# One order per engine through four batches of attention and mixture of experts

## The diff under test

The stages and the hardware loop go. A table of all the work of four batches, with a duration and predecessors for each piece, is run through a list scheduler when the kernel is built: it gives one fixed order for each engine and a bank for each unit of TensorE. Maxima, exponent and preparation units take a pair of the six ring banks, all other units one of banks 4 and 5. Feed-forward units have buffers and an accumulator of their own, so that they may stand among the attention of any batch; the key operand has two buffers, the exponent tiles three in place of four. The products of ones are gone, and the expert weights are stored to DRAM and read back by DMA, one row to 64 partitions. Cut to its core:

```diff
-NPT = 4
+NPT, NRV, NHB, NWB = 3, 3, 4, 4
-POST_AT, PREP_AT, LEAD_AT = ...
-ORDER = attention_order()
-PLACE = {u: n % 3 for n, u in enumerate(RING)}
+def work():
+    W = {}
+    ...
+                put(("oevac", b, w, g), "act", 0.62, (("pv", b, w, g, len(PV_STEPS[w]) - 1), 0.2), turn("oT", m - 1))
+    ...
+            put(("up", b, u), "pe", 0.69, ("xle", b, w), ("wlow", 0), used, unit("dn", m - NHB))
+            put(("relu", b, u), "act", 0.62, (("up", b, u), 0.2))
+            put(("sq", b, u), "act", 0.65, ("relu", b, u))
+            if not is_shared(u):
+                ...
+                put(("bc", b, routed_of(u)), "sp", 1.2, (("cst", b, w), 1.7), ...)
+                put(("had", b, u), "dve", 0.72, ("sq", b, u), (("bc", b, routed_of(u)), 2.2))
+            put(("dn", b, u), "pe", 0.87, ("sq" if is_shared(u) else "had", b, u), ...)
+    ...
+NBANK, SINGLES = 6, (4, 5)
+BANKS = {"max": 2, "exp": 2, "fill": 2, "up": 1, "mT": 1, "oT": 1, "aT": 1, "proj": 1, "xT": 1, "logits": 1, "cT": 1, "yT": 1}
+STARTUP, PERIOD = 40.0, 163.0
+OFF = {"att0": 0.0, "att1": 51.0, "ffn0": 184.0, "ffn1": 210.0, "prep": -71.0, "post": -52.0, "max": -50.0}
+UNIT_T = 4.6
+AHEAD = {"pe": 0.1, "dve": 0.0, "act": 0.1, "pool": 0.9, "sp": 0.0}
+def plan():
+    ...
+    while left:
+        could = {}
+        for kind, names in lines.items():
+            ...
+            at = max([free[eng]] + [done[n] + lag for n, lag in needs])
+            ...
+            could.setdefault(eng, []).append((at, due(name), name, spot))
+        for eng, c in could.items():
+            limit = max(min(x[0] for x in c), free[eng]) + AHEAD[eng]
+            pick = min((x for x in c if x[0] <= limit), key=lambda x: (x[1], x[0], str(x[2])))
+        ...
+    return order, place, behind, number, start, done
+ORDER, PLACE, BEHIND, NUMBER, _, _ = plan()
...
-        PT = sb("PT", [P, NPT, G, WIN])
+        RV = sb("RV", [P, NRV, WIN])
+        H = sb("H", [P, NHB, WIN])
+        OT = sb("OT", [P, NW, WIN])
+        WB = sb("WB", [P, NWB, WIN])
+        KA = sb("KA", [P, 2, NPAIR, NS], bf16)
+        TLG = sb("TLG", [P, 2, NT, NH])
-        om = ctx.enter_context(nc.psum_tensor("om", [P, 2, WIN], f32))
-        misc, opsum = om[:, 0, :], om[:, 1, :]
+        sums_ps = ctx.enter_context(nc.psum_tensor("sums_ps", [P, 2, WIN], f32))
+        opsum, dsum = sums_ps[:, 0, :], sums_ps[:, 1, :]
+        Cd = nc.dram_tensor("combine", [NW, NE, WIN], f32, kind="Internal").ap()
...
+            def broadcast(b, r):
+                n = b * ROUTED + r
+                if r % 16 == 0:
+                    sp.wait_ge(s_cst[r // 16], 16 * b + 16)
+                if n >= NWB:
+                    sp.wait_ge(s_had, n - NWB + 1)
+                for e in range(2):
+                    sp.dma_start(WB[HALF * e:HALF * e + HALF, n % NWB, :],
+                                 Cd[r // 16, 2 * (r % 16) + e].partition_broadcast(HALF)).then_inc(s_wb[n % NWB], 16)
+            for kind, b, *k in ORDER["sp"]:
+                ...
-            def filler(bank, n):
-                for _ in range(n):
-                    pe.matmul(bank, dense[:, 0:P], dense[:, :], start=True, stop=True)
-                            pe.matmul(st[:, 2 + routed % 2, :], exp_sel[:, k, :], CT[:, WIN * w:WIN * w + WIN],
-                                      start=True, stop=True).then_inc(s_bc, 1)
...
+            for kind, b, *k in ORDER["pe"]:
+                if kind == "fill":
+                    fill(b, *k)
+                elif kind == "max":
+                    max_unit(b, *k)
+                ...
-            batches(pe, body)
...
-                        dve.tensor_tensor(H[:, u % 4, :], V[:, u % 4, :], st[:, 2 + routed % 2, :], ALU.mult).then_inc(s_h, 1)
+                dve.tensor_tensor(H[:, m % NHB, :], RV[:, m % NRV, :], WB[:, r % NWB, :], ALU.mult).then_inc(s_had, 1)
```

More of the change, by code:

```diff
@@ L89 @@
 pos_pv, PVN = numbering(PV_STEPS)
-POST_STEPS = ["norm", "aT", "proj", "stats", "stats2", "apply", "xT", "logits", "score", "pairs", "groups", "groups2",
-              "experts", "experts2", "weights", "parts", "cT"]
+NPT, NRV, NHB, NWB = 3, 3, 4, 4
 UNITS = NW * NCH
-LAG = 3
-Y0_AT = NCH + LAG + 3
+ROUTED = NW * 16
 CHUNKS = [16, 17] + list(range(16))
-POST_AT = {}
-for _v, _step in zip((0, 2, 3, 4, 5, 6, 8, 10, 11, 12, 13, 14, 15, 16, 16, 17, 18), POST_STEPS):
-    POST_AT.setdefault(_v, []).append(_step)
@@ L104 @@
[L104 to L123, removed]
@@ L126 @@
[L126 to L130, removed]
@@ L155 @@
[L155 to L255, removed]
-                done["oevac", w, g] = free["act"]
-                turns.append((w, g))
-        elif kind == "exp":
-            w, g, n = exps.pop(0)
-            RING.append(("exp", pos_exp(w, g, n)))
-            done[RING[-1]] = run(("exp", w, g, n), start, 512 * col + (0.3 if EXP_UNITS[w][n][0] // 2 == w else 0.15), "act", 0.95)
-        else:
-            step = post.pop(0)
-            pe, rest, dve = POST_TIME[step]
-            order.append(("post", 0, 0, step))
-            last_post = start
-            streamed.append((start + pe, full_rows("post", 0, step)))
-            if pe:
-                free["pe"] = start + pe
-                start = free["pe"]
-            if dve:
-                free["dve"] = max(free["dve"], start) + dve
-                done["post"] = free["dve"] + rest - dve
-            else:
-                done["post"] = start + rest
-            if step in MISC_STEPS:
-                free["misc"] = done["post"]
-    return order
@@ L306, with unit_of, routed_of, is_shared @@
-MISC = misc_order()
-MISCN = len(MISC)
+FILLS = "xkqvlts"
+PIECES = len(PART_PAIRS)
+def unit_of(r):
+    return NCH * (r // 16) + 2 + r % 16
+def routed_of(u):
+    return 16 * (u // NCH) + u % NCH - 2
+def is_shared(u):
+    return CHUNKS[u % NCH] >= 16
+def pv_number(b, w, g, k):
+    return b * PVN + pos_pv(w, g, k)
+def step_of_exp(w, n):
+    return [x[0] for x in PV_STEPS[w]].index(EXP_UNITS[w][n][0])
+PVS = [(w, g, k) for w in range(NW) for g in range(NG) for k in range(len(PV_STEPS[w]))]
@@ new lines, with due @@
+UNIT_T = 4.6
+AHEAD = {"pe": 0.1, "dve": 0.0, "act": 0.1, "pool": 0.9, "sp": 0.0}
+ATTEND = ("max", "red", "mfin", "split", "mT", "mcopy", "rows", "exp", "expa", "pv", "oevac", "oT", "ocopy", "td", "et", "tailw")
+FFN = ("up", "relu", "sq", "bc", "had", "dn")
+FINISH = ("devac", "yT", "fin", "yst")
+PREP = ("xload", "stats1", "aggr1", "rstd1", "apply1", "fill", "evac", "tails", "sums", "ksplit", "qsplit", "prod", "kst", "kld", "qst",
+        "qld", "xres", "whigh", "wlow")
+def due(name):
+    kind, b = name[:2]
+    at = STARTUP + PERIOD * b
+    if kind in PREP:
+        return at + OFF["prep"] if b else -20.0
+    if kind in ATTEND:
+        w = name[2]
+        span = OFF["att1"] if w == 0 else PERIOD - OFF["att1"]
+        g = name[3] if len(name) > 3 else NG
+        at += (OFF["att1"] if w else 0.0) + span * g / NG
+        if len(name) > 4:
+            units = MAX_UNITS if kind in ("max", "red") else PV_STEPS if kind == "pv" else EXP_UNITS
+            at += span / NG * name[4] / len(units[w])
+        return at + (OFF["max"] if kind in ("max", "red") else 0.0 if len(name) > 4 else -20.0)
+    if kind in FFN:
+        w, n = divmod(name[2] if kind != "bc" else unit_of(name[2]), NCH)
+        return at + OFF[f"ffn{w}"] + n * UNIT_T - (2.0 if kind in ("dn", "had") else 0.0)
+    if kind in FINISH:
+        return at + OFF[f"ffn{name[2]}"] + NCH * UNIT_T
+    return at + (PERIOD if name[2] else OFF["att1"]) + OFF["post"]
@@ new lines, in plan @@
+def plan():
+    W = work()
+    lines, number = {}, {}
+    for name in W:
+        number[name] = len(lines.setdefault(name[0], []))
+        lines[name[0]].append(name)
+    heads = {kind: 0 for kind in lines}
+    done, start, free = {}, {}, {"pe": 0.0, "dve": 0.0, "act": 0.0, "pool": 0.0, "sp": 0.0}
+    order = {e: [] for e in free}
+    held, place, behind = [None] * NBANK, {}, {}
+    rows, left = 128, len(W)
+    while left:
+        could = {}
+        for kind, names in lines.items():
+            if heads[kind] == len(names):
+                continue
+            name = names[heads[kind]]
+            eng, us, needs = W[name]
+            if any(n not in done for n, _ in needs):
+                continue
+            at = max([free[eng]] + [done[n] + lag for n, lag in needs])
+            spot = None
+            if kind in BANKS:
+                when = []
+                for unit in held:
+                    end = (FREED_BY[unit[0]],) + unit[1:] if unit else None
+                    when.append(0.0 if unit is None else done[end] + 0.12 if end in done else 1e9)
+                if BANKS[kind] == 2:
+                    t, _, spot = min((max(when[j:j + 2]), -min(when[j:j + 2]), j) for j in range(0, NBANK, 2))
+                else:
+                    t, _, spot = min((max(when[j], at), -when[j ^ 1], j) for j in SINGLES)
+                if t > 1e8:
+                    continue
```

(246 more changed lines are left out.)

1232 lines of the change are left out of this document (495 added, 737 removed).

## What the kernel has to compute

```python
x = x + attn(layernorm(x))        # x: 4 batches x 1024 tokens x 128
x = x + moe(layernorm(x))

def attn(x):                      # 16 heads of 8
    q, k, v = split(x @ W_attn.T)
    K, V = sums of k, v over the sets [i*L, (i+1)*L - 1], L = 4, 8, ... 1024   # 511 sets
    logits = q @ K.T / sqrt(8), kept where t >= the set's last token
    tail = q . (sum of k over t's own unfinished block of four) / sqrt(8)
    att = softmax(concat(logits, tail))
    return (att[:-1] @ V + att[-1] * V_tail) @ W_proj.T

def moe(x):                       # 32 experts of 64, 2 shared blocks of 128
    scores = sigmoid(x @ gate_w.T)
    combine = 2.5 * normalized scores of the top 6 experts, out of the best 4 of 8 groups
    h = relu(x @ up_w.T)**2 * combine
    return h @ down_w + relu(x @ shared_up_w.T)**2 @ shared_down_w.T
```

## The kernel as it stood

| what | value |
|---|---|
| median of 3 runs | 755.75 us (745.4 to 757.9) |
| the profiled execution, its span | 755.39 us, 753.6 us |
| mean granted TensorE clock | 0.952 of full speed |
| instructions | 12810 |
| the chain that ended last | PE 57%, DVE 16%, issue 9%, ACT 7%, DMA 5% |
| DMA | 25.15 MB, mean 33 GB/s |

### One profiled run, no edit

How to read it: one execution, slowest core, us unless ns; L and a number is a source line. 1 busy time by engine, 2 the same in 40 slices (tenths; PEclk the granted TensorE clock), 3 DMA queues, 4 the chain that set the end, 5 groups by cost and what they waited for, 6 DMA issues and landing times.

```text
span 753.6 us, 12810 instructions
## 1 busy us (share of the span) xinstructions
PE 622.0 (83%) x3892; PEld 294.0 (39%) x3892; DVE 444.1 (59%) x1099; ACT 401.9 (53%) x579; POOL 118.8 (16%) x288
## 2 busy tenths in 40 slices
PE   3539788898987777799987878789896988879897
PEld 1313332454633223364643333245462422326453
DVE  2836876457554787357743687545754578724732
ACT  1305356766633446766642535676663344575664
POOL 2301212222000211215000121222200021120000
PEclk9759999999999999999998999999998999999999
DMA  6441000000451000000355000000046100000000
GB/s 198 117 114 28 2 3 2 1 1 22 126 86 47 2 3 2 2 1 0 83 101 95 3 2 3 2 0 1 22 92 100 35 2 3 2 2 1 0 15 14
DMA packets 23792, 25.15 MB, mean 33 GB/s; under 512 B 4168, under 2 KB 21768, under 8 KB 22440
## 3 DMA queue, kind: packets, MB, share of 16 engines
q1 hardware_dynamic: 23720, 24.26, 14.3%
HBM read 17.05 MB, written 6.82 MB: 32 GB/s over the span
## 4 chain that ended last, share of the span: by engine, by line
PE 57%; DVE 16%; issue 9%; ACT 7%; DMA 5%; SPq 3%; POOL 1%; DVEq 1%; ACTq 0%; POOLq 0%
PE om L1095 13%; PE ring L1073 11%; PE om L1029 9%; DVE MXR L1207 9%; ACT PT L796 4%; PE ring L935 4%; DMA QA<-q_parts 4%; PE ring L1081 3%; PE ring L879 3%; PE ring L976 2%; PE ring L1013 2%; PE om L922 2%; PE ring L970 2%; PE ring L1008 2%; SPq L556 1%
## 5 line engine op out<-in xcount | busy, mean ns | idle before, releaser
L1207 DVE TENSOR_REDUCE MXR<-ring 128x4 f32<-128x1024 f32 (+2 forms) x192 | 178.2, 952 | 101.7 <-PE ring L976 95.6
L796 ACT ACTIVATE PT<-ring 128x1024 f32<-128x1024 f32 x160 | 158.3, 1024 | 132.6 <-PE ring L1013 132.4
L1351 DVE TENSOR_TENSOR PT<-PT,ring 128x512 f32<-128x512 f32 x128 | 87.8, 686 | 108.0 <-ACT PT L832 103.4
L1095 PE MATMUL om<-PT,wdown 128*128 128x512 f32 x288 | 147.3, 599 | 0.0
L826 ACT ACTIVATE PT<-ring 128x512 f32<-128x512 f32 x144 | 85.9, 597 | 83.0 <-PE ring L1073 78.8
L1029 PE MATMUL om<-PT,VA 128*32 128x512 f32 (+1 forms) x768 | 90.0, 547 | 16.6 <-ACT PT L796 16.0
L1073 PE MATMUL ring<-XH,WUH 128*128 128x512 f32 x144 | 97.0, 673 | 0.0
L832 ACT ACTIVATE PT<-PT 128x512 f32<-128x512 f32 x128 | 80.8, 631 | 11.1 <-DVE PT L1351 1.2
L935 PE MATMUL ring<-dense 128*128 128x512 bf16 x132 | 44.8, 447 | 26.6 <-DVE MXR L1207 20.0
L643 POOL TENSOR_TENSOR MS<-MALL,zeros 128x16 bf16<-128x16 f32 x32 | 7.4, 231 | 356.1 <-DVE MALL L1222 351.5
L1013 PE MATMUL ring<-QA,KA 54*128 54x512 bf16 (+1 forms) x384 | 61.3, 350 | 2.6 <-DVE MXR L1207 1.8
(11 more groups left out here) (142 smaller groups left out, 737.8 us busy)
## 6 DMA issues: line engine op xcount, KB each, us to landing
QA<-q_parts SPq DMA_DIRECT2D x96, 64.0 KB
q_parts<-Qparts SPq DMA_DIRECT2D x24, 128.0 KB
KA<-k_parts SPq DMA_DIRECT2D x48, 64.0 KB
XP<-in_x_dram SPq DMA_DIRECT2D x4, 512.0 KB, 4.8
X<-in_x_dram SPq DMA_DIRECT2D x4, 512.0 KB, 10.0
out_dram<-Y SPq DMA_DIRECT2D x8, 256.0 KB, 3.1
k_parts<-Kparts SPq DMA_DIRECT2D x12, 128.0 KB
PT<-in_up_dram SPq DMA_DIRECT2D x1, 1152.0 KB, 6.1
```

The lines of the kernel that those rows point to most:

```text
L796: act.activation(dst, src, ACT.Exp, scale=SCALE).then_inc(s_exped, 1)
L1095: pe.matmul(opsum, wdown[:, CHUNKS[n], :], H[:, d % 4, :], start=(n == 0), stop=(n == NCH - 1)).then_inc(s_dn, 1)
L1207: ins = dve.reduce_max(MXR[:, g, i, :, q0:q0 + nq], banks(("max", u))[:, :, at:at + ns * nq].rearrange("p e (q s) -> p e q s", s=ns), AX.X)
L1351: dve.tensor_tensor(H[:, u % 4, :], V[:, u % 4, :], st[:, 2 + routed % 2, :], ALU.mult).then_inc(s_h, 1)
```

## Expected

It took TensorE (busy 622.0 of 753.6 us) and hand-overs to bound the kernel. 567 us of later TensorE work less 67 is 500, at share 0.90 555; with the first 95 it is 650, plus 35 makes 685 us, range 635 to 738.

## On the chip

The edit saved 7.2% of the run time.

The changed kernel takes 700.36 us (median of 10 runs, 691.28 to 712.12) where the kernel before takes 753.13 us (10 runs, 745.4 to 757.9): ratio 0.9285, 95% interval 0.9222 to 0.9349. The profiled execution has a span of 698.8 us.

What follows compares the result with a forecast made beforehand.

Steps and rivals of the forecast that it cites:

- the one it named second: At the seam between batches, TensorE is busy only 60.22 of 75 us; feed-forward units can stand in such gaps.
- The first 95 us stay: Start of the kernel: loads and a serial preparation, TensorE busy for 54.98 us, which the change keeps.
- Of 95.6 us of removed product records, 67 count: TensorE: products of ones (44.8 us) and expert-weight spreading (50.8) go; part is only overlap of neighbours, so 67 us count.
- The rest runs at the best share seen, 0.90: Behind the first 95 us: 500 us of TensorE work left, at busy share 0.90, takes 555 us.
- 35 us for stalls, a narrower ring and the end: Added 35 us: fixed orders stall on missed durations, two single-unit banks narrow the ring, last feed-forward units lack attention.
- The way to the other side: attention at the lower clock, near 836 us: Attention without products of ones: score and value products take twice as long, 151 us more; chance of slower overall 0.10.

## Review

### Why the prediction was right, and which of its terms were mis-sized

The forecast was 685 us in a range of 635 to 738, faster by over 2%; the kernel took 700.36 us, down from 753.13. The main cause of the measured gain is the one it named second: feed-forward units of one batch now stand among the attention of the next. With that alone forbidden again (the first exponent unit of a batch, the scores that go into Exp, held behind the last down product of the batch before, while its maxima may still stand earlier) the kernel took 767.59 us, 67 us more. Its profiled execution, 60 us above that of the changed kernel, says what the price is made of: behind the first 95 us TensorE was idle 39 us longer, and the records of its unchanged products were 21 us longer, at a mean granted clock of 0.89 in place of 0.95. Much of it is paid between one attention and the next: in three such stretches, 152 us together, TensorE was idle for 43 us, at a clock of 0.59 to 0.70, and VectorE was busy for 117 us. Letting the units stand among their own batch's attention is the smaller part: with that alone forbidden the kernel took 715.06 us, 14.7 us more.

The pieces do not add up to the 53 us won. Less TensorE work was worth about 15 us (below) and the meeting of two batches 67 us within the new order, so the new order must lose some 29 us elsewhere against the old one. The meeting's share of the gain over the old kernel is therefore put at 38 us (53 less 15) to 67 us, an estimate from these runs.

The steps, one by one.

- *The first 95 us stay.* They did: 49 us of TensorE work in them for 55 before. But they are not only loads and preparation: the first batch's attention begins in them (first value product at 62.7 us before, 70.8 after), and 9.2 of the 44.8 us of products of ones stood there.
- *Of 95.6 us of removed product records, 67 count.* This term was mis-sized. TensorE's busy time behind the first 95 us fell by 29 us, from 567 to 538. The two pieces taken one at a time: leaving the products of ones out of the old kernel took 6 us off (ratio 0.9914), and putting 128 products of the shape that spread the expert weights into the new one added 8.8 us. So the two are worth about 15 us where the sum had 67; the second was priced in the new order only, not in the old one. Three things stand behind it. Records of pipelined products overlap their neighbours: the 128 products had 49.4 us of records and raised TensorE's busy time behind the first 95 us by 10.5. The products of ones stood largely in waits: TensorE was idle 26.6 us just ahead of them. And they held the clock: without them 0.90 to 0.91 was granted in the old kernel in place of 0.94 to 0.96, and its value and exponent products took 16.4 us more (100.0 and 67.7 for 90.0 and 61.3). How much each of the three takes was not separated.
- *The rest runs at the best share seen, 0.90.* TensorE is busy 537.88 of 604 us there, 0.891; before it was 567 of 659, 0.860. This term carried the prediction. The Trainium skill's page Perfetto Trace Analysis (Optimization Strategy) says that a kernel with several regimes may gain by interleaving them. The trace agrees: with the batches kept apart VectorE was the busiest engine between two attentions (117 of 152 us, TensorE 109) and TensorE within one (62.9 of 76 us, VectorE 34.0), and the kernel took 67 us more.
- *35 us for stalls, a narrower ring and the end.* The stalls came: maxima units waited 34.2 us for key and query loads that landed some 6.4 us after their issue, where the planner's table of durations has 1.8 (a maxima unit is the scores that VectorE reduces to a maximum per row). But this term was taken on top of a share that holds such waits already. The two misses pull opposite ways: 95 + 538/0.891 = 699, where the sum was 95 + 500/0.90 + 35 = 685. That they nearly cancel is luck: the 38 us of work counted off too much are 42 us at that share, and the 35 us were not needed on top of it.
- *The way to the other side: attention at the lower clock, near 836 us.* The clock did fall, from 0.952 to 0.922 over the whole run and from 0.97 to 0.95 behind the first 95 us, and exponent and value products have 62.9 and 92.4 us of records now for 61.3 and 90.0. That it was the feed-forward products that held the clock is not shown: with the next batch's attention kept apart, exponent and value products took 59.9 and 89.6 us, no longer than with them, and an attention with few feed-forward units ran at 0.97. The clock fell between the attentions instead. In the old order leaving out the products of ones did lengthen them, by 16.4 us and not by 151.

The stalls cannot simply be read as time to be won. With 6.5 us planned for these loads the waits for them fell to 6.9 us and the kernel took 711.93 us, 11.6 more: exponent units waited 10.0 us for the rows of maxima, which pass through the same queue, and maxima units waited 15.1 us for VectorE (6.0 before). The records of TensorE's products were 11.3 us longer as well, at 0.93 for 0.95. Open stays why the new order with both kinds of meeting forbidden, 769.1 us, is about 2% slower than the old kernel. Behind the first 95 us its records are shorter (556.2 us for 567.0) and its idle time is longer (110.8 for 92.0). Down products wait 21.8 us for hidden values there and 0.0 us in the old kernel, which points at the path of the hidden values. The planner's target times, which place a batch's feed-forward units from 184 us on where a batch's period is 163, and banks 4 and 5, which serve single units and pairs alike, are other candidates; none was tried by itself.

### What to carry to other kernels

Before pricing removed work by its records, ask what stands beside it: 95.6 us of records were worth some 15 us, and letting independent work of two batches meet was worth 38 to 67. Work that looks useless may also hold the clock for what stands behind it, so its removal is tried alone first. Find the stretch with the worst busy share, ask whether independent work from another batch could legally stand there, and price it by the best share the same kernel shows. A fixed order needs durations from the chip, DMA landings under load above all, but a better number in one place may only move the wait: time every new plan.

### What the runs showed of the hardware

- In a stretch of 5 us in which TensorE did nothing the granted clock was 0.71 on average. In the 4 us behind it, with TensorE busy throughout, it was 0.50 (1.2 GHz), and a pair of down products took 2.07 us for 1.13 later. The Trainium skill's page TensorE: Matmul & The Clock Gate (What's actually happening) gives 1.2 GHz for an idle engine; the trace agrees.
- Products that compute nothing cost little here: 128 of them made the new kernel 8.8 us longer, 0.07 us each, and the granted clock behind the first 95 us was 0.97 for 0.95. Taking 132 of them out of the old kernel made it 6 us shorter, though the clock fell to 0.90 or 0.91 from 0.94 to 0.96 and value products took 100.0 us for 90.0. How much of their price the clock gave back was not separated.
- Spreading the expert weights by 256 DMAs of 128 KB raised the traffic from 25.15 to 58.75 MB. A broadcast landed 3.1 us (median) after its issue, and VectorE waited 18.4 us in 8 waits for them. In one stretch of 4 us the DMA engines were busy throughout, at 267 GB/s.
